# A graph layer's segment sums: order of the early groups, form of the one-hots, split of the mixer, and the loads of the joining stages

### Which function is being tuned?

```python
xn = _layernorm(x)
# graph layer
deg_out, deg_in = clip(counts of src, 1), clip(counts of dst, 1)
h = xn * rsqrt(deg_out)[:, None]
m = segment_sum(h[src], dst, N) * rsqrt(deg_in)[:, None]
g = (m @ W_gc + b_gc) + (xn @ W_res + b_res)
g = batch_norm(g + top2_of_64_experts(g))
# mixer: attention with a state shared by all nodes, then gelu(h2 @ W1 + b1) @ W2 (256 -> 1024 -> 256)
x = x + g + mixer(xn)
x = x + top2_of_8_experts(_layernorm(x))
```

### Which lines change?

1. The early groups are put in another order: after group 2, each of the groups 3 to 8 is followed by two degree products (before: blocks of three products, each block ahead of a group), and the nodes' own products are spread singly among them. Groups 9 to 12 stand around the degree scaling.
2. The eight one-hots of a unit are written by two instructions over four of them each, instead of eight.
3. The mixer begins at group 13 instead of 11, with seven groups to each of its five rounds (before: 8, 7, 8, 7, 7). The bias additions to `acc` move from ahead of the mixer into its first round.
4. The running unit count stays in a register; the prefix sums of the table are gone.
5. The joining stages read tile by tile (25 pairs of transfers, even tiles issued by SyncE, odd tiles by ScalarE) instead of by five groups of five tiles on SyncE.

```diff
-MIX_AT = (11, 19, 26, 34, 41, 48)
+MIX_AT = (13, 20, 27, 34, 41, 48)
...
-                    now = windows
-                    for n, reach_by in enumerate((1, 2, 4, 8, 16, 32)):
...
-                    nc.vector.tensor_copy(tab[:, 1, :], windows[:])
-                    then(nc.vector.tensor_tensor(tab[:, 0, :], now[:], windows[:], ALU.subtract))
+                    then(nc.vector.tensor_copy(counts[:], windows[:]))
...
-                    for c in range(GC):
-                        done = nc.vector.tensor_scalar(hot[:, c, :], r.row[0:TE, 0:W], base, nodes(c), ALU.add, ALU.is_equal)
+                    half = [TE, GC // 2, W]
+                    for c in range(0, GC, GC // 2):
+                        done = nc.vector.scalar_tensor_tensor(hot[:, c:c + GC // 2, :], r.row[0:TE, 0:W].unsqueeze(1).broadcast_to(half), base,
+                                                              nodes(c).broadcast_to(half), ALU.add, ALU.is_equal)
...
                 def segment(g):
-                    before = dve.value_load(tab[0:1, 0, g:g + 1], min_val=0, max_val=EG * WINDOWS)
-                    count = dve.value_load(tab[0:1, 1, g:g + 1], min_val=1, max_val=WINDOWS)
+                    before = done_units[0]
+                    count = dve.value_load(counts[0:1, g:g + 1], min_val=1, max_val=WINDOWS)
...
+                    done_units[0] = dve.snap(count + before)
...
                 (VectorE)
                 segment(2)
-                segment(3)
                 split_ids(...)
                 mark(0)
                 mark(1)
-                segment(4)
-                for n in range(4):
-                    for x in range(3):
-                        mark(2 + 3 * n + x)
-                    segment(5 + n)
+                for n in range(6):
+                    segment(3 + n)
+                    mark(2 * n + 2)
+                    mark(2 * n + 3)
+                segment(9)
                 keep_degree()
-                scale_own_nodes(range(0, 4))
-                segment(9)
-                scale_own_nodes(range(4, 7))
-                added_up_to(9)
+                scale_own_nodes(range(0, 3))
+                segment(10)
+                scale_own_nodes(range(3, 7))
+                segment(11)
+                added_so_far()
                 add_own_nodes(range(0, 7))
                 stage_q(0)
-                segment(10)
+                segment(12)
                 keep_q(0)
-                add_biases()
                 for g in range(NG):
...
                     for n in range(first + 2, last - 1):
                         segment(n)
+                        if g == 0:
+                            add_biases(n - first - 2)
...
                 (TensorE)
-                segment(3)
-                own_nodes(range(3, 5))
-                count_halves(0)
-                count_halves(1)
-                segment(4)
-                own_nodes(range(5, 7))
-                for n in range(4):
-                    for x in range(3):
-                        count_halves(2 + 3 * n + x)
-                    segment(5 + n)
+                for n in range(6):
+                    segment(3 + n)
+                    count_halves(2 * n)
+                    count_halves(2 * n + 1)
+                    if n < 4:
+                        own_nodes(range(3 + n, 4 + n))
+                segment(9)
+                count_halves(12)
+                count_halves(13)
                 spread_degrees()
...
                 (combine)
+        def load_tile(queue, i):
+            for p0, p1 in ((0, SPLIT), (SPLIT, T)):
+                queue.dma_start(y[p0:p1, i, :], pair_rows[i][p0:p1]).then_inc(y_in[i], 16)
...
-                for g in range(NG):
-                    for p0, p1 in ((0, SPLIT), (SPLIT, T)):
-                        sp.dma_start(y[p0:p1, U * g:U * (g + 1), :], pair_rows[g][p0:p1]).then_inc(y_in[g], 16)
+                for i in range(0, NT, 2):
+                    load_tile(sp, i)
...
             def _(act):
+                for i in range(1, NT, 2):
+                    load_tile(act, i)
                 for g in range(NG):
                     act.wait_ge(s["gates_turned"], U * g + U)
```

More of the change, by code:

```diff
@@ L539, in graph_and_mix @@
         gathered = [s[f"row_in{n}"] for n in range(RING)]
-        base_bc, base_i, tab = sb("base_bc", [TE, EG]), sb("base_i", [1, EG], I32), sb("tab", [1, 2, EG], I32)
+        base_bc, base_i, counts = sb("base_bc", [TE, EG]), sb("base_i", [1, EG], I32), sb("counts", [1, EG], I32)
         dst_t = sb("dst_t", [TE, GC, EG])
@@ L553, in graph_and_mix @@
             reach, windows = es("reach", [EG, 8]), es("windows", [1, EG])
-            run = [es(f"run{v}", [1, EG]) for v in range(2)]
             spread_rows = [es(f"spread_rows{v}", [LO, 4, T]) for v in range(2)]
@@ L719, in mark_nodes @@
                 def mark_nodes(base, nodes):
-                    for c in range(GC):
-                        done = nc.vector.tensor_scalar(hot[:, c, :], r.row[0:TE, 0:W], base, nodes(c), ALU.add, ALU.is_equal)
+                    half = [TE, GC // 2, W]
+                    for c in range(0, GC, GC // 2):
+                        done = nc.vector.scalar_tensor_tensor(hot[:, c:c + GC // 2, :], r.row[0:TE, 0:W].unsqueeze(1).broadcast_to(half), base,
+                                                              nodes(c).broadcast_to(half), ALU.add, ALU.is_equal)
                     done.then_inc(s["unit_ready"], 1)
+                done_units = [0]
                 def segment(g):
-                    before = dve.value_load(tab[0:1, 0, g:g + 1], min_val=0, max_val=EG * WINDOWS)
-                    count = dve.value_load(tab[0:1, 1, g:g + 1], min_val=1, max_val=WINDOWS)
+                    before = done_units[0]
+                    count = dve.value_load(counts[0:1, g:g + 1], min_val=1, max_val=WINDOWS)
                     base = dve.value_load(base_i[0:1, g:g + 1], min_val=0, max_val=N - 1)
@@ L738, in segment, with added_so_far @@
                             group = dve.snap(((j + 65 - count) >> 6).with_bounds(min_val=0, max_val=1) + g)
-                            mark_nodes(base_bc[:, ds(group, 1)], lambda c: dst_t[:, c, ds(group, 1)])
+                            mark_nodes(base_bc[:, ds(group, 1)], lambda c: dst_t[:, c:c + GC // 2, ds(group, 1)])
                         else:
-                            mark_nodes(base_bc[:, g:g + 1], lambda c: dst_t[:, c, g:g + 1])
+                            mark_nodes(base_bc[:, g:g + 1], lambda c: dst_t[:, c:c + GC // 2, g:g + 1])
                     dve.sem_inc(s["rows_free"], 1)
[L744 to L748, removed]
+                    done_units[0] = dve.snap(count + before)
+                def added_so_far():
+                    dve.wait_ge(s["unit_ready"], done_units[0] + 1)
                 def mark(n):
@@ L793, in add_own_nodes, with add_biases @@
                     dve.wait_ge(s["xres_added"], batch[-1] + 1)
-                def add_biases():
-                    then(nc.vector.tensor_tensor(a.b2_bc[:], a.b2_bc[:], a.beta_bc[:], ALU.add))
-                    for g in range(NG):
-                        at = slice(U * g, U * (g + 1))
-                        nc.vector.tensor_tensor(r.acc[:, at, :], r.acc[:, at, :], a.b2_bc[:].unsqueeze(1).broadcast_to([T, U, D]),
-                                                ALU.add).then_inc(s["acc_biased"], 1)
+                def add_biases(g):
+                    if g == 0:
+                        then(nc.vector.tensor_tensor(a.b2_bc[:], a.b2_bc[:], a.beta_bc[:], ALU.add))
+                    at = slice(U * g, U * (g + 1))
+                    nc.vector.tensor_tensor(r.acc[:, at, :], r.acc[:, at, :], a.b2_bc[:].unsqueeze(1).broadcast_to([T, U, D]),
+                                            ALU.add).then_inc(s["acc_biased"], 1)
                 def stage_q(g):
@@ L863, in _ @@
                 group_tables()
-                mark_nodes(base_bc[:, 0:1], lambda c: dst_t[:, c, 0:1])
+                mark_nodes(base_bc[:, 0:1], lambda c: dst_t[:, c:c + GC // 2, 0:1])
                 key_maximum()
@@ L900, in _ @@
                         segment(n)
+                        if g == 0:
+                            add_biases(n - first - 2)
+                    if g == 0:
+                        for n in range(last - first - 3, NG):
+                            add_biases(n)
                     if g + 1 < NG:
@@ L905, in _ @@
                 segment(EG - 1)
-                added_up_to(EG - 1)
+                added_so_far()
                 dve.sem_inc(s["all_added"], 1)
@@ L977, in attention_state @@
                     done.then_inc(s["m_ready"], 1)
+                done_units = [0]
                 def segment(g):
-                    before = pe.value_load(tab[0:1, 0, g:g + 1], min_val=0, max_val=EG * WINDOWS)
-                    count = pe.value_load(tab[0:1, 1, g:g + 1], min_val=1, max_val=WINDOWS)
+                    before = done_units[0]
```

(34 more changed lines are left out.)

### What did one profiled run look like?

One profiled execution on the slowest core, in us unless ns is written; L12 is line 12 of the kernel. 1 busy time (PEld: TensorE's weight loads), 2 busy tenths in 40 slices (PEclk: granted clock), 3 DMA queues, 4 the chain that ended last, 5 costly groups with the idle time before them and its releaser, 6 DMA issues. The chain is left out here.

```text
span 1543.4 us, 28946 instructions
## 1 busy us (share of the span) xinstructions
PE 1243.6 (81%) x7815; PEld 1058.2 (69%) x7815; DVE 734.9 (48%) x2210; ACT 327.4 (21%) x941; POOL 715.1 (46%) x701
## 2 busy tenths in 40 slices
PE   3936967589898989898259999999957637999956
PEld 3624656468686868688139989999945626999954
DVE  5653354653434353425733332333356863556637
ACT  2510100020212021203123222332213122233220
POOL 1157466477777777610125555555500004566630
PEclk9967865689999999995569999999969557999985
DMA  5084222333333333312047889787660205222239
GB/s 128 2 278 136 59 58 69 100 103 106 102 105 100 106 103 106 92 30 78 6 136 249 262 269 322 255 269 244 204 154 25 67 17 170 83 92 71 85 98 232
DMA packets 124383, 199.47 MB, mean 129 GB/s; under 512 B 17480, under 2 KB 78818, under 8 KB 124311
## 3 DMA queue, kind: packets, MB, share of 16 engines
q1 hardware_dynamic: 90827, 114.80, 24.7%
q0 software_dynamic: 32400, 83.51, 18.4%
q10 hardware_dynamic: 1084, 0.28, 0.1%
HBM read 166.51 MB, written 37.03 MB: 132 GB/s over the span
## 5 line engine op out<-in xcount | busy, mean ns | idle before, releaser
L627 POOL DMA_INDIRECT graph_rows<-scaled_nodes,src_idx x391 | 397.1, 1016 | 188.9 <-issue 113.8
L990 PE MATMUL graph_psum<-graph_hot,graph_rows 128*128 128x128 f32 x1568 | 215.9, 304 | 23.4 <-DVE graph_hot L722 16.6
L990 PEld LDWEIGHTS graph_psum<-graph_hot,graph_rows 128*128 128x128 f32 x1568 | 211.1, 219 | 30.1 <-DVE graph_hot L722 19.1
L1530 PE MATMUL graph_experts_psum<-graph_experts_xT,graph_experts_w1s 128*128 128x128 f32 x1360 | 167.6, 277 | 3.1 <-DMA graph_experts_w1s<-in_gnn_w 2.4
L1530 PEld LDWEIGHTS graph_experts_psum<-graph_experts_xT,graph_experts_w1s 128*128 128x128 f32 x1360 | 159.8, 193 | 4.3 <-DVE graph_experts_xT L1448 2.8
L1540 PE MATMUL graph_experts_psum<-graph_experts_w2s,graph_experts_hidden 128*128 128x256 f32 x672 | 159.0, 380 | 0.7 <-ACT graph_experts_hidden L1498 0.7
L1498 ACT ACTIVATE graph_experts_hidden<-graph_experts_psum,graph_experts_b1T 128x128 f32<-128x128 f32 x340 | 96.9, 368 | 220.3 <-PE graph_experts_psum L1530 219.9
L1422 POOL DMA_INDIRECT graph_pairs<-graph_experts_y,graph_experts_y_idx x84 | 86.3, 1027 | 123.1 <-DVE graph_experts_x_idx L1452 89.3
L733 DVE TENSOR_SCALAR graph_base_bc<-graph_base_bc 128x1 f32<-128x1 f32 x49 | 7.5, 154 | 279.1 <-PE graph_psum L990 266.8
L1540 PEld LDWEIGHTS graph_experts_psum<-graph_experts_w2s,graph_experts_hidden 128*128 128x128 f32 x672 | 121.3, 191 | 13.8 <-issue 0.9
L1414 POOL DMA_INDIRECT graph_experts_x<-graph_tokens,graph_experts_x_idx x90 | 90.6, 1007 | 82.9 <-DVE graph_experts_x_idx L1452 56.7
(11 more groups left out here) (457 smaller groups left out, 1628.5 us busy)
## 6 DMA issues: line engine op xcount, KB each, us to landing
graph_experts_w1s<-in_gnn_w SPq DMA_DIRECT2D x64, 512.0 KB, 4.8
graph_experts_w2s<-in_gnn_w SPq DMA_DIRECT2D x64, 512.0 KB, 5.1
graph_rows<-scaled_nodes,src_idx POOLq DMA_INDIRECT x391, 2.8
graph_pairs<-graph_blank SPq DMA_DIRECT2D x1, 5600.0 KB
graph_combine_y<-graph_pairs SPq DMA_DIRECT2D x5, 1120.0 KB
dense_combine_y<-dense_pairs SPq DMA_DIRECT2D x5, 1120.0 KB
dense_experts_w1s<-in_ffn_W SPq DMA_DIRECT2D x8, 512.0 KB, 3.9
dense_experts_w2s<-in_ffn_W SPq DMA_DIRECT2D x8, 512.0 KB, 4.0
```

Source lines behind the costliest of these rows:

```text
L627: nc.gpsimd.indirect_dma_start(out=rows[:, GC * n + c, :], out_offset=None, in_=a.h_dram[:, :], in_offset=bass.IndirectOffsetOnAxis(ap=a.s ...
L990: done = nc.tensor.matmul(seg[:, c * W:(c + 1) * W], rows[:, GC * (g % RING) + e, c * 128:(c + 1) * 128], hot[:, e, :], start=e == 0, stop ...
L1530: done = nc.tensor.matmul(up_ps[v][:, j * W * B:(j + 1) * W * B], w1s[:, n, c, j * 128:(j + 1) * 128], xT[:, v, c, :], start=c == 0, stop= ...
```

### How fast was the old version?

| | before |
|---|---|
| median of 3 runs | 1543.62 us (1541.17 to 1547.23) |
| profiled execution: own time, span | 1545.24 us, 1543.4 us |
| busy: TensorE matmul / VectorE / GpSimd / ScalarE | 1243.6 / 734.9 / 715.1 / 327.4 us |
| gather of source rows on GpSimd (L627), 391 issues | 397.1 us busy, 188.9 us idle before them |
| products of the segment sums (L990) | 215.9 us on TensorE |
| one-hots of the segment sums (L722) | 111.6 us on VectorE |
| mixer products (L1062, L1070) | 98.1 + 89.3 us on TensorE |

### Did it help?

Faster: a run takes 2.7% less time than it did.

The changed kernel takes 1504.55 us (median of 4, 1499.21 to 1508.62) against 1545.42 us before (median of 4, 1541.17 to 1547.36): 0.973 of the time before, 95% interval 0.9705 to 0.9755, 40.9 us less. The forecast was 1516 us with a range of 1500 to 1532. The profiled execution took 1504.28 us, its span is 1502.6 us.

A forecast was written before the change was run, and what follows sets the result against it. The prediction took VectorE and TensorE's alternation, not the gather, to set the early graph stage's pace. Early groups 14 us, rounds 11.7 and one-hots about 5 made together 30, less 2 for joining: 1516 us, range 1500 to 1532.

The forecast's parts named there:

- The early groups: Groups 3 to 13, graph stage: 12 us each, 13 added near 298 instead of 11 at 312.6, gaining 14 us.
- the bias additions: Ahead of the first mixer group: the biases, 7.1 us, leave the path, within the early groups' 14 us.
- The cheaper one-hots: Where TensorE waits for one-hots, about once a round and some times before: two instructions give back about 5 us.
- Seven groups to each round: Five mixer rounds: seven groups each, two having had eight, remove two times 5.9, 11.7 us.
- The joining stages: Both joining stages: shorter 7.48 us wait for first tiles, but ScalarE's 24 transfers precede gate copies; costing 2 us.
- The case against: Graph stage: products stay 6.44 us, early groups 16.3 each, 13 at 345, time 1564 us; chance of slower 0.05.

### Why the forecast came out right in sum and wrong in its parts

**The main cause.** Most of the 41 us come from the order of the early groups: with that order alone put back into the changed kernel it took 1536.31 us instead of 1504.55, 31.8 us more, while all the other changes together, under the old order, were worth 9.1 us (1545.42 to 1536.31). Before, the degree products stood in blocks ahead of a group, and TensorE waited 17.8 us between the additions of groups 2 and 8 for VectorE to write their marks (the one-hot halves that they multiply). With the new order TensorE has the products that were marked a group earlier to do while VectorE prepares the next one-hots. In that stretch TensorE's idle time fell from 22.0 to 0.4 us and its busy time from 73.0 to 50.6 us, as the granted clock rose from 0.73 to 1.00 of full. With the old order put back the idle time was 15.9 us and the clock 0.85. So less idle time and a higher clock came together in these runs; how much of the gain the order would bring at an unchanged clock was not measured apart.

**The early groups were mis-sized.** The forecast put 12 us on each of the eleven groups from 3 to 13, so 14 us of gain with group 13 at 298 us. The trace has 10.0 us each ((273.56 - 164.01) / 11), group 13 at 273.56 and a gain of 39.0 us. The direction and the mechanism were right. The size was not: the forecast worked the 12 us out from no row. They fit groups 9 to 13 (11.9 us each) and miss groups 3 to 8, which hold the degree products (8.4 us each). In groups 3 to 9 the 32 product records took 3.73 to 3.83 us at a granted clock of 1.00, where before the change they had taken up to 6.49 us. A smaller part of the same step was misread: the bias additions were to take 7.1 us off the path, but before the change the product of group 11 ended only at 311.07 us and the additions at 312.62, so they held the path up by at most 1.5 us.

**The cheaper one-hots were mis-sized too.** The two instructions in place of eight were counted as 5 us, by TensorE's waits for them alone. With the eight single one-hots put back the kernel took 1523.52 us, 19.0 us more. Not all of that belongs to the edit. In the traces, which are 20.5 us apart, 12.7 us were lost between groups 2 and 13 and 4.2 in the mixer's five rounds; 5.6 came after group 48, where the two kernels don't differ, and group 2 came 2.0 earlier. In groups 8 and 9 TensorE waited 9.1 us for gathered rows, and not at all in the changed kernel. The gather, which before the change stood still 62.8 us for buffers, does so for only 9.7 us with the new order, so what lengthens it is felt: the rows of groups 7 to 9 took GpSimd 46.9 us with the single one-hots and 35.3 us with the paired ones. There six gathers, each beside marks that directly follow the single one-hots, took 3.4 to 4.5 us; beside the same marks behind paired one-hots a gather took about 1.5. So the form of a VectorE instruction mattered through GpSimd, a path that the forecast didn't price. The Trainium skill, "SBUF — State Buffer", section "Who interferes with whom", says that a VectorE instruction with two inputs in SBUF contends with a GpSimd instruction that reads SBUF. The trace agrees as far as the marks and the paired one-hots go, which read two tensors: beside marks behind paired one-hots gathers took up to 1.49 us and beside the paired one-hots alone up to 1.48, but beside the single one-hots, which read one, at most 1.06. Why the same marks cost a gather so much more behind single one-hots isn't shown by any run here; marks that followed other `tensor_scalar` instructions in the same run cost a gather 1.48 us.

**In the mixer rounds less of it arrived than the waits suggest.** TensorE's waits for one-hots between the first mixer group and group 48 fell from 13.4 to 6.3 us. Waits of TensorE there, engine line, releaser, us, times, longest; before:

```profile
PE graph_psum L990 <- DVE graph_hot L722: 13.4, 7, 3.0
```

after:

```profile
PE graph_psum L990 <- DVE graph_hot L715: 6.3, 4, 1.8
```

But the product behind the wait takes longer. The second group of the last round, before and after:

```profile
624.25 5.47 PE L990 MATMUL graph_psum<-graph_hot,graph_rows 128*128 128x128 f32 x32 [2.96 <-DVE graph_hot L722]
```

```profile
572.89 6.46 PE L990 MATMUL graph_psum<-graph_hot,graph_rows 128*128 128x128 f32 x32 [1.78 <-DVE graph_hot L715]
```

The granted clock during that product was 0.69 before and 0.57 after. Wait and product together take 8.43 us before and 8.24 after. Rounds of seven groups take 74.25 to 74.98 us before and 73.4 to 75.3 after. The undoing shows somewhat more: with the eight single one-hots put back the five rounds took 376.15 us instead of 371.99.

**Seven groups to each round.** For giving all five mixer rounds seven groups, where two had eight, the forecast counted 11.7 us. The rounds themselves did shrink by 11.1 us (383.04 to 371.99), since a round of eight had taken 79.95 and 79.27 us. But the two groups now stand ahead of the mixer and cost their time there: with the mixer begun at group 11 again and those two groups taken back into the rounds, the kernel took 1499.2 us, not more than the changed kernel's 1504.55. As a part of the sum this term was worth nothing.

**The joining stages.** Reading tile by tile with ScalarE issuing the odd tiles was counted as costing 2 us over the two stages; it cost 9.9 us between the two traces. ScalarE issues 24 transfers, 10.5 us of issuing in the second stage, before it copies the first gates, and each bias product waits for them. With the same small transfers all issued by SyncE the kernel took 1493.1 us, 11.4 us less. The forecast had named this mechanism but let the earlier arrival of the first tile pay for it; VectorE adds the tile and the bias product in one instruction, and waited 10.93 us for that product. The Trainium skill, "DMA: Bandwidth & Descriptors", section "Issuing engines are not separate DMA queues", says that issuing from several engines only saves the time of issuing. The run agrees: with one issuer the waits for transfers in the second stage sum to 0.8 us.

**The case against.** Products that stay at 6.44 us and early groups that keep 16.3 us each would have given 1564 us. It didn't come: between groups 2 and 8 the granted clock was 1.00, and the products took 3.73 to 3.83 us.

**The sum.** 14 us forecast against 39 measured (early), 12 + 5 against 11 (rounds), -2 against -10 (joining): 29 by the forecast's terms (which it rounded to 28), 41 measured (these three give 40, and about 1 came between them). The misses went opposite ways, and that is why the total stayed in its range: it is luck. The miss of the early groups alone, 25 us, would have put the time near 1491 us, below the range (an estimate: 1516 - 25). The undone parts don't add up to 41 us (31.8 + 19.0 - 11.4 - 5.4 = 34.0), and what remains was not taken apart; the bias additions, the register count and the shorter tables were not undone by themselves. That group 2 came 1.95 us earlier tells little of the tables: three runs with the same instructions up to there reached it at 162.05 to 164.92 us.

### What carries over to other kernels?

When two engines alternate on a chain, put independent work of the one that would wait directly behind each of its links, prepared one link ahead; on TensorE it paid twice here, as the idle time went (22.0 to 0.4 us) and the granted clock rose (0.73 to 1.00). Before an engine is given transfers to issue, look at what else waits in its order: 24 issues, 10.5 us, stood ahead of five small copies (0.89 us) that everything needed. And a term for fewer items in one stage is only a gain if the items don't reappear in the stage before it.

### What did the runs show of the hardware?

A gather instruction on GpSimd takes 0.95 us alone, and 0.94 to 1.06 beside single fp32 one-hots. Beside two bf16 marks (the one-hot halves for the degree counts) that directly follow eight such one-hots it took 3.4 to 4.5 us and, in the kernel before, up to 5.69 us beside three; in the runs with paired one-hots no gather took longer than 1.61 us beside the same marks, or 2.27 us beside anything. The 32 product records of a unit took 3.73 to 3.84 us where the granted clock during them was 1.00, and 6.3 to 6.8 us where it was 0.54 to 0.58, near the lower of the two levels. A wait ahead of them doesn't settle which it is: after 2.10 us of waiting they took 3.84 us in one run, after 1.78 us 6.46 in another. ScalarE spent 10.5 and 11.2 us on issuing 24 transfers, 0.44 to 0.47 us each.
